# Equal edges in a graph network: 0/1 masks over eight columns, multiplied on PE with ones and weight parts

## What was changed

Groups have eight columns instead of four (104 groups). For column `u` of a group DVE makes a 0/1 mask over the columns from `u` on: 1 where the keys are equal (in the column's own block only from the own edge on). Its row sum says whether another edge of the group follows. PE takes each 128x128 block of the mask as weights and multiplies it with a 128x4 operand: ones, and the edge weight in three bf16 parts. It accumulates in PSUM, so counts and weight sums of a group come out together; ACT copies them and DVE adds the three parts. Two columns are done in each half step: nine 128-blocks of mask, nine weight loads and nine matmuls. 56 groups are done in the sort, 6 in the lists, 42 in the sums; none in the first pass or in the convolutions. Weights are no longer stored in device memory and broadcast, but turned once on PE at the start. Of the weight columns 176 (22 groups) are scattered between the counts, instead of 160 (40 groups of four).

```diff
-    CH = 4
+    CH = 8
-    IN_SORT, IN_PASS, IN_SUMS = 84, 54, 72
-    W_SORT, W_LISTS = 28, 12
-    W_AHEAD = W_SORT + W_LISTS
+    IN_SORT, IN_LISTS, IN_SUMS = 56, 6, 42
+    LISTED = IN_SORT + IN_LISTS
+    W_AHEAD = 22
...
+        def two_columns(q):
+            return (q, 0), (CH - 1 - q, (CH - q) * P)
+
+        def make_masks(dve, g, q, slot, n, local, turn):
+            if q == 0:
+                dve.wait_ge(pair_landed[slot].h, pair_landed[slot].at(turn * 16 + 16))
+            dve.wait_ge(s_mul.h, s_mul.at(n - 1))
+            for u, at in two_columns(q):
+                w = (CH - u) * P
+                ins = nc.vector.scalar_tensor_tensor(
+                    pair["hits"][:, q % 2, at:at + w], pair["keys"][:, slot, u * P:CH * P].bitcast(F32),
+                    keyC[:, bass.ds(g * CH + u, 1)].bitcast(F32), early[:, 0:w], ALU.is_equal, ALU.mult,
+                    accum_out=pair["later"][:, bass.ds(local * CH + u, 1)])
+            ins.then_inc(s_mask.h, 1)
+
+        def multiply_masks(pe, g, q, slot, n, sums, turn):
+            pe.wait_ge(s_mask.h, s_mask.at(n + 1))
+            if q == 0:
+                pe.wait_ge(s_part.h, s_part.at(turn * 2 + slot - 1))
+            for u, at in two_columns(q):
+                of = vals[:, bass.ds((g * CH + u) * 4, 4)]
+                for v in range(u, CH):
+                    ins = nc.tensor.matmul(sums[:, v * 4:(v + 1) * 4],
+                                           pair["hits"][:, q % 2, at + (v - u) * P:at + (v - u + 1) * P], of,
+                                           start=u + v == 0, stop=u == min(v, CH // 2), skip_group_check=True)
+            ins.then_inc(s_mul.h, 1)
+
+        def part_sums(act, g, n, local, sums):
+            act.wait_ge(s_mul.h, s_mul.at(n + 1))
+            of = sums[:, 0:4 * CH].rearrange("p (v k) -> p v k", k=4)
+            nc.scalar.activation(tot[:, bass.ds(g * CH, CH)], of[:, :, 0], ACT.Copy)
+            nc.scalar.activation(pair["parts"][:, bass.ds(local * CH, CH), :], of[:, :, 1:4],
+                                 ACT.Copy).then_inc(s_part.h, 1)
...
# sort, DVE (behind pos_i of the half step)
-                                for u in range(u0, u0 + CH // 2):
-                                    if k < 3:
-                                        ins = count_equal(i * 3 + k, u, k)
-                                    else:
-                                        ins = weigh_equal(i, u, k, 0)
+                                e = j // 4
+                                make_masks(dve, i * 2 + e, j % 4, e, n, i * 2 + e, i)
# sort, PE
                                 keys_of(n + 1, 1 - h)
+                                e = j // 4
+                                multiply_masks(pe, i * 2 + e, j % 4, e, n, (pcnt, pbase)[e], i)
...
# first pass, DVE
-                        ins = count_equal(i * 2 + (IN_SORT + t), u, t)
...
# sums, PE
+                    with pe.Fori(0, with_pairs) as i:
+                        for j in range(BODY):
+                            step(i, j)
+                            e = j // 4
+                            multiply_masks(pe, i * 2 + (FIRST + e), j % 4, e, i * BODY + j, pP[:, e, :], i)
# sums, DVE
-                            for u in range(u0, u0 + CH // 2):
-                                ins = count_equal(i * 4 + (IN_SORT + IN_PASS + k), u, k)
+                            step(i, j, lambda d: True,
+                                 lambda: make_masks(dve, i * 2 + (FIRST + e), j % 4, e, i * BODY + j, e, i))
...
# POOL
-            for g in range(W_AHEAD, NCH, 2):
-                add_weight_pair(pool, g)
+            for g in range(W_AHEAD, NCH):
+                add_weights(pool, g)
...
# beside the count convolutions, DVE
-                            if aside:
-                                aside.compare(dve, q * NB + b)
```

More of the change, by code:

```diff
@@ L91, in build @@
     EC_ = -(-E // (2 * P)) * 2
-    CH = 4
+    CH = 8
     NCH = -(-EC_ // CH)
     KB = -(-NCH * CH // P)
-    MARK = 1024.0
-    assert NCH % 2 == 0 and CH * P < MARK and SB == NB
-    IN_SORT, IN_PASS, IN_SUMS = 84, 54, 72
-    W_SORT, W_LISTS = 28, 12
-    W_AHEAD = W_SORT + W_LISTS
-    assert W_AHEAD % 2 == 0 and NCH % 2 == 0
-    assert IN_SORT + IN_PASS + IN_SUMS >= NCH and CH * (IN_SORT + IN_PASS + IN_SUMS) <= KB * P
+    assert SB == NB
+    IN_SORT, IN_LISTS, IN_SUMS = 56, 6, 42
+    LISTED = IN_SORT + IN_LISTS
+    W_AHEAD = 22
+    assert LISTED + IN_SUMS == NCH
     A_TILES = 2 * NB
@@ L187, in build, with pair_buffers, part @@
         idx, keyC = sb(top, "idx", [P, W], I32), sb(top, "keyC", [P, W], I32)
[L188 to L192, removed]
-        pair = {}
-        def pair_buffers(c, slots):
-            pair["keys"] = sb(c, "bk", [P, slots, CH * P], I32)
-            pair["hits"] = sb(c, "hit", [P, CH, CH * P], BF16)
+        spill = sb(top, "spill", [P, CH], I32)
+        early = sb(top, "early", [P, CH * P], BF16)
+        vals = sb(top, "vals", [P, NC * 4], BF16)
+        gdst_i = sb(top, "gdst_i", [P, TI], I32)
+        pair = {}
+        def pair_buffers(c, n, room=None):
+            k, m, both_masks = 2 * CH * P, n * CH, (CH + 1) * P
+            if room is None:
+                room = sb(c, "pairs", [P, k + both_masks + 6 * m])
+            at = [0]
+            def part(width):
+                at[0] += width
+                return room[:, at[0] - width:at[0]]
+            pair["keys"] = part(k).rearrange("p (a b) -> p a b", a=2).bitcast(I32)
+            pair["hits"] = part(both_masks).bitcast(BF16).rearrange("p (a b) -> p a b", a=2)
+            pair["later"] = part(m)
+            pair["parts"] = part(3 * m).rearrange("p (a b) -> p a b", b=3)
+            pair["m"], pair["x"] = [part(m).bitcast(I32) for _ in range(2)]
         dinv = sb(top, "dinv", [P, NB])
@@ L370, in build @@
         s_wadd = sem("weights_added")
-        s_cmpd = ring["groups_compared"]
-        s_wcmp = ring["weight_groups_compared"]
+        s_mask = ring["masks_made"]
+        s_mul = ring["masks_multiplied"]
+        s_part = ring["sums_parted"]
         s_idx = sem("indices_made")
[L374 to L377, removed]
+        pair_landed = [sem(f"pairs{k}_landed") for k in range(2)]
         def load_keys(eng, g, slot):
@@ L412, in by_group @@
             def by_group(v):
-                return v.rearrange("p (a b) -> p a b", b=2 * CH)
-            step(dve.tensor_scalar(m, tot[:, at], MARK, -1.0, ALU.is_lt, ALU.mult), 1)
+                return v.rearrange("p (a b) -> p a b", b=CH)
+            step(dve.tensor_scalar(m, pair["later"][:, :], 1.5, -1.0, ALU.is_lt, ALU.mult), 1)
             step(dve.tensor_tensor(x, idx[:, at], m, ALU.bitwise_and), 2)
[L417 to L440, removed]
+            step(dve.tensor_tensor(by_group(idx[:, at]), by_group(x), bc_mid(spill[:, :], n), ALU.bitwise_xor), 3)
+            step(dve.tensor_reduce(wsum[:, at], pair["parts"][:, :, :], AX, ALU.add), 4)
         def add_counts(pool, g):
@@ L447, in add_counts, with add_weights @@
                 scatter(cnt_t, idx[:, k:k + 1], tot[:, k:k + 1], s_cadd)
[L449 to L461, removed]
+        def add_weights(pool, g):
+            if g:
+                pool.wait_ge(s_wadd.h, s_wadd.at(16 * CH * g))
+            for k in range(CH * g, CH * g + CH):
                 scatter(wgt_t, idx[:, k:k + 1], wsum[:, k:k + 1], s_wadd)
         def weights_with(g):
-            n = W_AHEAD * CH
-            return range(g * n // NCH, (g + 1) * n // NCH)
+            return range(g * W_AHEAD // NCH, (g + 1) * W_AHEAD // NCH)
         def sort_stage(keyf, fields, rec, cnt):
@@ L496, in sort_stage @@
                           for v in (same, ohT[:, :, :, :].rearrange("p a u q -> p (a u q)"))]
-                kk = sb(c, "kk", [P, KB, P], I32)
-                sf, df = sb(c, "sf", [P, KB, P]), sb(c, "df", [P, KB, P])
-                sC, dC = sb(c, "sC", [P, W]), sb(c, "dC", [P, W])
-                shi, slo, tfW, tiW = hi[:, 0:W], lo[:, 0:W], tf[:, 0:W], ti[:, 0:W]
[L501 to L508, removed]
+                room = sb(c, "room", [P, 9 * W])
+                first = [room[:, k * W:(k + 1) * W] for k in range(9)]
+                kk = first[0].bitcast(I32).rearrange("p (k c) -> p k c", k=KB)
+                sf, df = [v.rearrange("p (k c) -> p k c", k=KB) for v in first[1:3]]
+                sC, dC = first[3:5]
+                vals4 = vals[:, :].rearrange("p (c k) -> p c k", k=4)
+                shi, slo, tfW, tiW = hi[:, 0:W], lo[:, 0:W], tf[:, 0:W], ti[:, 0:W]
+                dhi, dlo = first[1:3]
+                pos, wC = first[5], first[6][:, 0:NC]
+                qi, ri = [v.bitcast(I32) for v in first[7:9]]
+                earlyf = first[7][:, 0:P]
+                pair_buffers(c, IN_SORT, room)
                 slot = sb(c, "slot", [P, RING, HALF, rec.shape[1]])
+                assert RING * HALF * rec.shape[1] >= W
```

(160 more changed lines are left out.)

180 lines of the change are left out of this document (45 added, 135 removed).

## The program it belongs to

```python
# layer 0: attention over edges; the "first pass" makes a score and a message per edge,
# the "sums" add them up by node
ex = jnp.exp(qk - m[row]); denom = segment_sum(ex, row)
aggr = segment_sum(alpha[..., None] * msg, row)
# layer 1: three graph convolutions: edges counted, with norm = dinv[src] * dinv[dst]
for W, b in ((W0, b0), (W1, b1), (W2, b2)):
    msg = (h @ W)[src] * norm[:, None]
    h = segment_sum(msg, dst) + b
# layer 2: the same sum with edge_weight
agg = segment_sum(edge_weight[:, None] * x[row], col)
# layer 3: a sum by node of rows chosen by edge type
```

## Where the time went without the edit

| stretch (us) | what runs | busy us of 250 in it |
|---|---|---|
| 250 to 1480 | sort of the edges | 750 to 1000: PE 191.68, DVE 220.43, POOL 191.87 |
| 1950 to 3155 | first pass of layer 0 | 2250 to 2500: PE 198.36, DVE 193.17, POOL 180.62 |
| 3440 to 4600 | sums of layer 0 | 3500 to 3750: PE 231.30 (740 matmuls), DVE 207.94, POOL 204.54 |
| 5014 to 6762 | three count convolutions | 5250 to 5500: PE 224.25, DVE 181.25, POOL 160.31 |
| 6762 to 6821 | end of layer 1 | |
| 6910 to 7440 | weight convolution | 7000 to 7250: PE 250.00, DVE 3.50, POOL 0.00 |

### Its profile

The page is one execution under the profiler, slowest core; times in us unless marked ns, Lnnn a source line. Parts: engine busy times, 40 slices in busy tenths (PEclk is TensorE's granted clock), DMA queues, the critical chain, the costliest instruction groups (busy, mean ns, idle before and its releaser), DMA issues. The chain is left out here.

```text
span 8994.4 us, 120235 instructions
## 1 busy us (share of the span) xinstructions
PE 6310.9 (70%) x25321; PEld 4069.2 (45%) x25321; DVE 5652.3 (63%) x15294; ACT 1202.3 (13%) x3633; POOL 5648.6 (63%) x4337
## 2 busy tenths in 40 slices
PE   3777774247777716999961799989993998655552
PEld 2677773136666603444431444444451554333331
DVE  8888887557777798887656745865502005544446
ACT  0111110034444400000012100000000002100000
POOL 0677776577767778888888766656655000477772
PEclk6555555567777755555556899999996999755555
DMA  7888883658888813444321899999994884311111
GB/s 315 289 300 312 313 302 74 173 120 228 230 225 229 229 12 55 74 72 67 53 22 1 272 321 328 331 322 324 319 300 102 306 298 175 119 52 52 52 52 34
DMA packets 1276671, 1676.31 MB, mean 186 GB/s; under 512 B 588423, under 2 KB 1072132, under 8 KB 1246694
## 3 DMA queue, kind: packets, MB, share of 16 engines
q1 hardware_dynamic: 886236, 1117.52, 38.3%
q0 software_dynamic: 338688, 205.34, 14.6%
q10 hardware_dynamic: 51600, 351.75, 9.9%
HBM read 1194.15 MB, written 480.42 MB: 186 GB/s over the span
## 5 line engine op out<-in xcount | busy, mean ns | idle before, releaser
L346 POOL DMA_INDIRECT wgt_t<-wsum,idx x832 | 1485.0, 1785 | 758.7 <-DMA wgt_t<-wsum,idx 439.1
L346 POOL DMA_INDIRECT cnt_t<-tot,idx x832 | 1537.5, 1848 | 430.4 <-issue 232.3
L342 POOL DMA_INDIRECT G<-rel_t,gi x880 | 835.8, 950 | 1113.4 <-ACT gi L1192 845.0
L346 POOL DMA_INDIRECT rec_s<-slot,pos_i x896 | 916.1, 1022 | 504.6 <-issue 446.7
L2154 PE MATMUL pS<-At,Z 128*128 128x448 f32 x2800 | 1077.5, 542 | 42.0 <-DMA At<-cnt_t 42.0
L342 POOL DMA_INDIRECT Z<-kv_t,bw x880 | 863.3, 981 | 346.7 <-issue 245.2
L1214 PE MATMUL pw<-oh,G 128*128 128x128 f32 x1760 | 564.1, 469 | 550.9 <-DVE oh L1230 403.2
L2154 PEld LDWEIGHTS pS<-At,Z 128*128 128x128 f32 x2800 | 524.6, 190 | 548.3 <-issue 498.8
L1926 PE MATMUL pw<-oh,Y 128*128 128x128 f32 x1760 | 697.1, 500 | 81.5 <-DVE Y L1947 81.4
L1214 PEld LDWEIGHTS pw<-oh,G 128*128 128x128 f32 x1760 | 416.2, 319 | 698.7 <-issue 450.9
L392 DVE SCALAR_TENSOR_TENSOR hit<-bk,keyC,early 128x512 bf16<-128x512 f32 x840 | 603.7, 744 | 120.8 <-DMA bk<-key_d 110.3
(11 more groups left out here) (454 smaller groups left out, 10258.6 us busy)
## 6 DMA issues: line engine op xcount, KB each, us to landing
At<-cnt_t SPq DMA_DIRECT2D x300, 1568.0 KB, 9.4
wgt_t<-zt ACTq DMA_DIRECT2D x100, 1568.0 KB
At<-wgt_t SPq DMA_DIRECT2D x100, 1568.0 KB, 8.4
cnt_t<-zt ACTq DMA_DIRECT2D x60, 1568.0 KB
cnt_t<-zt SPq DMA_DIRECT2D x40, 1568.0 KB
bk<-key_d SPq DMA_DIRECT2D x238, 256.0 KB, 3.7
Z<-q_t SPq DMA_DIRECT2D x880, 66.0 KB
u_d<-V SPq DMA_DIRECT2D x220, 256.0 KB
```

The source lines that it names most:

```text
L342: nc.gpsimd.indirect_dma_start(dst, None, table, bass.IndirectOffsetOnAxis(ap=idx.bitcast(U32), axis=0),).then_inc(s.h, 16)
L346: nc.gpsimd.indirect_dma_start(table, bass.IndirectOffsetOnAxis(ap=idx.bitcast(U32), axis=0), src, None,  **({"compute_op": ALU.add} if ad ...
```

## Expected

Two chains bound the kernel, PE's count convolutions and POOL's weight scatters, POOL last. Layer 0 127 us later, convolutions 208 us shorter, weight convolution near 6,750 instead of 6,910: 160 us gained, 8,840 us, between 8,740 and 8,950.

## Timing with the edit

Run time went down by 1.8%.

| | median us (runs) | of before, 95% interval |
|---|---|---|
| before | 9001.67 (4) | |
| changed | 8838.25 (4; 8832.71 to 8853.73) | 0.982 [0.9803, 0.9837] |

The kernel is 163 us faster. The profiled execution of the changed kernel took 8832.71 us, its span 8830.9 us.

The account below looks back on a forecast made before the run.

Parts of the forecast that it names:

- The weight scatters would be ready by 6,670 us and no longer hold up the last convolution: Before the weight convolution: POOL does 97 scatters instead of 87, has 16 fewer left, and is ready by about 6,670 us.
- What the comparisons cost beside the convolutions: Beside the count convolutions, without comparisons and broadcast loads: PE 702 matmuls in 250 us instead of 628, POOL 97 scatters for 87.
- The three convolutions would take 1,540 us instead of 1,748: Count convolutions on PE: 4,200 matmuls at the faster rate take about 1,540 us with their joints, not 1,748.
- Nine weight loads and four-column matmuls cost PE 1.0 us: PE in each half step: nine weight loads with four-column matmuls, priced from four bf16 loads in 0.43 us, cost about 1.0 us.
- The sort would be 60 us longer: Sort: PE becomes the limit at about 5.7 us a step against 5.4, weight broadcast waits go; about +60 us.
- The sums would be 127 us longer, because PE is full: Sums stage, PE already full: 168 steps of about 6.1 us instead of 144 of 5.4, about 127 us longer.
- The first pass would give back 60 us, since POOL's gathers set its pace: First pass, comparisons gone: POOL's gathers set the pace, so only some 60 of 93.8 us waited for DVE come back.
- Layer 0 and with it the convolutions would be 127 us later: End of layer 0: it ends, and the count convolutions start, 127 us later than before.
- The strongest other way: Sort and sums: PE's mask multiplications cost twice as much, layer 0 300 us later, about 9,080 us; no separate chance, slower 0.06.

## Afterwards

### Why the prediction was right, and where its steps were not

The prediction was 8,840 us with the weight convolution starting near 6,750; measured were 8,838 us and 6,751. The main cause was named rightly: the comparisons and broadcast loads beside the count convolutions are gone. With both put back the kernel took 8983.4 us, so 145 of the 163 us gained come from there. The comparisons alone, put back, cost 77 us (8915.3), the loads alone 38 (8876.1); the last 18 us no run takes apart. That the number came out within 2 us is luck: several steps were off and nearly cancelled, and the chain that set the time was not the one that the sum was made of.

- **The weight scatters would be ready by 6,670 us and no longer hold up the last convolution.** This step failed. POOL's last weight scatter started at 6737.9 us, and only POOL was at work from 6,720 to 6,740. The gain is POOL's chain made shorter, not POOL off the path: without 176 of the weight columns the kernel became 42 us faster still. Of the 68 us between 6,670 and 6,738, 36 lie in the step's own sum. Behind the last count scatter stood 664 weight columns, 9 fewer than before and not 16; at the rate that the step names, 97 in 250 us, they take 1,711 us (measured: 1,703) and end near 6,714. The other 32 us the step missed because the counts end later: the last count scatter came at 5034.7 us instead of 5002.7. Between the first pass and that point 144 weight columns are scattered instead of 132, and the waits for a landing of counts grew from 77.5 to 134.3 us. Whether groups of eight made the latter was not tried.
- **What the comparisons cost beside the convolutions.** Right in mechanism for PE (it had waited 78.4 us for DVE; 80.6 with the comparisons alone back). For POOL the prediction had only the count of scatters. The runs show the mechanism: a scatter instruction lasts 1.77 to 1.79 us with DVE's comparisons beside it, and 1.56 without, whether the loads are there or not.
- **The three convolutions would take 1,540 us instead of 1,748.** The saving was mis-sized: their tile loads span 1,602 us instead of 1,741, 139 us saved and not 208. The step counted 4,200 matmul instructions at 702 in 250 us. The 300 that turn the sums on PE (200, 50 and 50 in the trace) are among those 702 as well; 4,500 x 250/702 = 1,603 us.
- **Nine weight loads and four-column matmuls cost PE 1.0 us.** Mis-sized: nine took 0.40 us in the trace. The price was taken from bf16 loads that were each followed by a matmul of 50 columns (0.43 us for four).
- **The sort would be 60 us longer.** Its scatters ran from 263.2 to 1498.5 us instead of 251.6 to 1476.3, 11 us longer. PE needed 0.40 us for the masks of a half step, not 1.0, and waited for DVE's masks in the trace (24.1 us ahead of 900 of their matmuls); that PE would be the limit does not fit this.
- **The sums would be 127 us longer, because PE is full.** 110 us were measured (3378.7 to 4647.1 us for their matmuls, from 3441.6 to 4599.8), but the reason was in good part another: PE waited 88.9 us for masks, and DVE stood still 64.9 us at the loop's 20 turns. With 40 short instructions ahead of the loop these stops went, PE's waits for masks fell to 41.8 us and the stage was 47 us shorter. The rest of the 110 us was not taken apart.
- **The first pass would give back 60 us, since POOL's gathers set its pace.** Right: its gathers run from 1953.3 to 3087.2 us instead of 1948.8 to 3150.2, 67.5 us shorter, and POOL's waits for DVE fell from 93.8 to 37.6 us.
- **Layer 0 and with it the convolutions would be 127 us later.** Layer 0 ended 51 us later (its last instruction at 5049.7 instead of 4999.1), mostly because the sort was cheaper than forecast. The convolutions started only 36 us later, because before the change they had waited another 14.7 us for POOL's counts. These 91 us more than made up for the 69 by which the convolutions' saving fell short: by the sum layer 1 would end at 6,740 us (6,821 + 127 - 208), and it ended at 6,718. POOL then held the weight convolution until 6,751, which is where the sum had put it for PE's chain. So the start came out right for another reason than the forecast's.
- **The strongest other way, PE's mask work at twice its price and 300 us lost in layer 0,** did not come: that work was less than half of the price assumed.

### What to carry to other kernels

Where two chains end within a few tens of microseconds of each other, a saving in one shows only as far as the other lets it: 40 short instructions that made layer 0's sums 47 us shorter left the time as it was, and the same instructions were worth 51 us once POOL's queue was shorter. So work that is moved away from a stretch should be judged by what it did to every engine there; here DVE's comparisons, which DVE had time for, slowed at once the turning of the sums on PE and POOL's scatters. A rate read from a window counts all instructions of an engine, so the work it is divided into has to count them all, too.

### What the hardware showed that I had not expected

- POOL's indirect scatter lengthens while DVE compares: 1.56 us in the changed kernel, 1.79 us with the comparisons put back, 1.56 us with 84 MB of loads put back instead. The Trainium skill, page "SBUF — State Buffer", section "Who interferes with whom", says that a DVE instruction with two SBUF inputs contends with a GpSimd instruction that reads SBUF; the comparisons read keys and a second tile, so the runs agree with it in direction. No run here separates the port from other reasons.
- The position of a loop in DVE's instruction stream cost 47 us of a stage: a loop of 334 DVE instructions stood still 64.9 us in 20 turns, some 3.2 us each, while the instruction queue moved 110 packets between 3,400 and 4,560 us; 40 instructions put ahead of it brought that to 33 packets, and the stops went. The Trainium skill, page "Runtime: NRT & Kernel Launch", section "Instruction fetch mechanics", says that an engine keeps two blocks of 256 instructions and that a taken branch to a place outside them waits for a fetch. The packets and the stops agree with that; where the loop lay relative to such blocks no trace shows.
- Nine loads of 128x128 bf16 weights with four-column matmuls took 0.40 us, 45 ns each, at a mean granted clock of 0.52 from 300 to 1,400 us, near the lower of the clock's two levels (1.2 GHz).
